# A selective scan with its gate fills moved by half a step and its matmul queue in single pieces

## The diff under test

In PE's queue of a slot there are now eight turns in place of four, each with one running sum and at most one other piece. The third fill of step T + 1 comes at turn 2, the first two fills of step T + 2 at turns 4 and 6 (before, all three fills of step T + 1 came in slot T, at quarters 0, 1 and 3). The transposes of `turn` are split in two, `turn_dtx` at turn 3 and `turn_bc` at turn 5. The matmuls for a block's step sizes move from the end of the slot to turn 3. ACT keeps its order within a slot. The preparation of blocks starts one slot earlier on PE, ACT and POOL; on DVE its four pieces stand in one slot, in place of two. The number of a fill is looked up in a table, `fill_of`.

```diff
@@ -278,12 +278,15 @@
     offset = lambda q: CH * (steps[q][1] - blocks[steps[q][3]][1])
 
 
-    done, n = {}, 0
+    fill_of, n = {}, 0
     for T in slots:
-        if valid(T + 1):
-            n += TILES
-            done[T + 1] = n
-        n += 2 * (T + 6 in first_of) + (T + 7 in first_of)
+        order = [(T + 1, 2)] if valid(T + 1) else []
+        order += [("dt", T + 7, 0), ("dt", T + 7, 1)] * (T + 7 in first_of) + [("rows", T + 8)] * (T + 8 in first_of)
+        order += [(T + 2, 0), (T + 2, 1)] if valid(T + 2) else []
+        for piece in order:
+            fill_of[piece] = n
+            n += 1
+    last_fill = lambda q: fill_of[q, 2] + 1
 
     with ExitStack() as ctx:
         sb = lambda name, shape, dt=F32: ctx.enter_context(nc.sbuf_tensor(name, shape, dt))
...
@@ -403,10 +408,10 @@
                                           start=True, stop=True)
                 mm.then_inc(filled, 1)
 
-            def turn(q):
-
-                k, c, b, n = steps[q]
-                off, x, half = offset(q), positions(n), slice(HALF * b, HALF * (b + 1))
+            def turn_dtx(q):
+
+                b, n = steps[q][2], steps[q][3]
+                off, half = offset(q), slice(HALF * b, HALF * (b + 1))
                 if q >= 2:
                     pe.wait_ge(r_done, NP * (q - 1))
                     pe.wait_ge(bc_copied, q - 1)
...
@@ -418,6 +423,12 @@
                 nc.tensor.matmul(ps_m[0:CH, q % 2, 0:EM], dtx[:, n % 2, b, at], s.ident[:, :], start=True, stop=True)
                 nc.tensor.matmul(ps_m[0:CH, q % 2, EM:E], dtx[half, n % 2, 2, at], s.ident[half, half],
                                  start=True, stop=True)
+
+            def turn_bc(q):
+
+                k, _, b, n = steps[q]
+                off, x, half = offset(q), positions(n), slice(HALF * b, HALF * (b + 1))
+                at = slice(off, off + CH)
                 bc, cols = ps_m[0:CH, q % 2, E:E + 2 * N], slice(2 * N * b, 2 * N * (b + 1))
                 nc.tensor.matmul(bc, x[:, b, at], s.x_bc[:, k % 2, b, cols], start=True, stop=False)
                 nc.tensor.matmul(bc, x[half, 2, at], s.x_bc[half, k % 2, 2, cols], start=False, stop=True).then_inc(turned, 1)
...
@@ -445,28 +456,29 @@
                                  s.ident[0:CH, 0:CH], start=True, stop=True).then_inc(y_back, 1)
 
             for T in slots:
-                for i in range(4):
-
-                    q, p = (T, 2 * i - 2) if i else (T - 1, NP - 2)
+                for i in range(NP):
+
+                    q, p = (T, i - 2) if i >= 2 else (T - 1, NP - 2 + i)
                     if valid(q):
                         running_sum(q, p)
-                        running_sum(q, p + 1)
                     if i == 0 and valid(T - 2):
                         turn_back(T - 2)
                     if i == 2 and valid(T + 1):
-                        turn(T + 1)
-                    elif valid(T + 1):
-                        decay_sums(T + 1, (0, 1, None, 2)[i])
-                if T + 6 in first_of:
-                    steps_of(first_of[T + 6], (0, 1))
-                    steps_of(first_of[T + 6], (2,))
-                if T + 7 in first_of:
-                    step_rows(first_of[T + 7])
+                        decay_sums(T + 1, 2)
+                    if i == 3 and T + 7 in first_of:
+                        steps_of(first_of[T + 7], (0, 1))
+                        steps_of(first_of[T + 7], (2,))
+                    if i == 3 and T + 8 in first_of:
+                        step_rows(first_of[T + 8])
+                    if i == 3 and valid(T + 1):
+                        turn_dtx(T + 1)
+                    if i in (4, 6) and valid(T + 2):
+                        decay_sums(T + 2, i // 2 - 2)
+                    if i == 5 and valid(T + 1):
+                        turn_bc(T + 1)
 
         @block.scalar
         def _(act):
-            fills = 0
-
             def banks_of(f):
 
                 act.wait_ge(filled, f + 1)
...
@@ -476,7 +488,7 @@
 
                 if j == 0 and q >= 3:
                     act.wait_ge(h_done, NP * (q - 2))
-                at = banks_of(done[q] - TILES + j)
+                at = banks_of(fill_of[q, j])
                 return nc.scalar.activation(
                     phi[0:CH, q % 3, :, 64 * j:64 * (j + 1)].rearrange("p n (g e) -> p g n e", e=DG),
                     ps_s[0:CH, at:at + 2, :].rearrange("p g (n e) -> p g n e", e=DG), ACT.Exp, scale=-1.0)
...
@@ -524,20 +536,17 @@
                 if valid(q):
                     decay_of(q, 0)
                     decay_of(q, 1)
-                if T + 4 in first_of:
-                    log_of(first_of[T + 4])
+                if T + 5 in first_of:
+                    log_of(first_of[T + 5])
                 if valid(q):
                     gate_of(q, 0).then_inc(taken, 1)
                     gate_of(q, 1).then_inc(taken, 1)
                     gate_of(q, 2).then_inc(gated, 1)
                     decay_of(q, 2).then_inc(taken, 1)
-                    fills = done[q]
-                if T + 6 in first_of:
-                    softplus(first_of[T + 6], fills)
-                    fills += 2
                 if T + 7 in first_of:
-                    copy_rows(first_of[T + 7], fills)
-                    fills += 1
+                    softplus(first_of[T + 7], fill_of["dt", T + 7, 0])
+                if T + 8 in first_of:
+                    copy_rows(first_of[T + 8], fill_of["rows", T + 8])
 
         @block.gpsimd
         def _(pool):
...
@@ -598,16 +607,14 @@
                 if valid(T - 1):
                     fold(T - 1, 1)
                     rest_of(T - 1)
-                if T + 5 in first_of:
-                    softplus(first_of[T + 5], 0)
-                if T + 3 in first_of:
-                    softplus(first_of[T + 3], 2)
+                if T + 6 in first_of:
+                    softplus(first_of[T + 6], 0)
+                    softplus(first_of[T + 6], 1)
+                if T + 4 in first_of:
+                    softplus(first_of[T + 4], 2)
+                    softplus(first_of[T + 4], 3)
                 if valid(T):
                     fold(T, 0)
-                if T + 5 in first_of:
-                    softplus(first_of[T + 5], 1)
-                if T + 3 in first_of:
-                    softplus(first_of[T + 3], 3)
                 if T > 6 and T % 3 == 0 and T < 25:
                     permute(T // 3 - 3)
             pool.wait_ge(y_row, Q)
...
@@ -667,7 +674,7 @@
 
                 b, g = steps[q][2], NP * q + p
                 if p == 0:
-                    dve.wait_ge(taken, done[q])
+                    dve.wait_ge(taken, last_fill(q))
                 dve.wait_ge(summed, g + 1)
                 for i, n in enumerate(pairs[p]):
                     ins = v_.scalar_tensor_tensor(hr[:, b, n, :], ps_sum[:, g % 2, i * E:(i + 1) * E],
...
@@ -700,21 +707,18 @@
             v_.memset(bcs[96:128, :, :], 1.0).then_inc(rows_set, 1)
             dve.wait_ge(rows_set, 2)
             for T in slots:
-                for i in range(4):
-                    q, p = (T, 2 * i - 4) if i >= 2 else (T - 1, 2 * i + 4)
-                    for j in range(2):
-                        if valid(q):
-                            states(q, p + j)
-                        if valid(T):
-                            inputs(T, 2 * i + j)
+                for i in range(NP):
+                    q, p = (T, i - 4) if i >= 4 else (T - 1, i + 4)
+                    if valid(q):
+                        states(q, p)
+                    if valid(T):
+                        inputs(T, i)
                     if i == 1 and valid(T - 2):
                         add_y(T - 2)
-                    if i == 3 and T + 3 in first_of:
-                        running_steps(first_of[T + 3], 0)
-                    if i < 2 and T + 2 in first_of:
-                        running_steps(first_of[T + 2], i + 1)
-                    if i == 2 and T + 2 in first_of:
-                        weighted_steps(first_of[T + 2])
+                    if i in (3, 4, 5) and T + 3 in first_of:
+                        running_steps(first_of[T + 3], i - 3)
+                    if i == 6 and T + 3 in first_of:
+                        weighted_steps(first_of[T + 3])
                 if valid(T + 1):
                     copy_bc(T + 1)
             dve.wait_ge(y_added, Q)
```

More of the change, by code:

```diff
@@ L345, in _ @@
             for k in (2, 3):
-                sp.wait_ge(filled, done[max(q for q in range(Q) if steps[q][0] == k - 2)])
+                last = max(q for q in range(Q) if steps[q][0] == k - 2)
+                sp.wait_ge(filled, last_fill(last))
+                sp.wait_ge(turned, last + 1)
                 for own, name in ((s.adiag, "adiag"), (s.x_bc, "x_bc"), (s.x_dt, "x_dt"), (s.wdt, "wdt")):
@@ L627, in running_steps @@
                     if n >= 2:
-                        dve.wait_ge(filled, done[last_step(n - 2)])
+                        dve.wait_ge(filled, last_fill(last_step(n - 2)))
```

## What the kernel has to compute

```python
dlt = jax.nn.softplus(dlt)
dA = dlt[..., None] * A_log[None, :, :, None, :]
phi = jnp.exp(-jnp.cumsum(dA, axis=3))
dbx = dlt[..., None] * jnp.swapaxes(b, 2, 3)[:, :, None] * xs[..., None]
h = phi * jnp.cumsum(dbx / (phi + 1e-12), axis=3)
y = jnp.einsum('bkdln,bknl->bkdl', h, c) + Ds[None, :, :, None]
```

## Baseline

| | before |
|---|---|
| median of 3 runs | 3383.17 us (3382.09 to 3385.25) |
| profiled execution, own time | 3380.55 us |
| its span | 3378.7 us |
| PE busy | 2795.4 us (83%) |
| DVE busy | 2255.3 us (67%) |
| ACT busy | 1805.3 us (53%) |
| POOL busy | 1481.4 us (44%) |
| mean granted clock of PE | 0.823 |

### Profiler output for the unedited kernel

The page is one execution under the profiler, slowest core; times in us unless marked ns, Lnnn a source line. Parts: engine busy times, 40 slices in busy tenths (PEclk is TensorE's granted clock), DMA queues, the critical chain, the costliest instruction groups (busy, mean ns, idle before and its releaser), DMA issues. The chain is left out here.

```text
span 3378.7 us, 29792 instructions
## 1 busy us (share of the span) xinstructions
PE 2795.4 (83%) x8914; PEld 1411.2 (42%) x8914; DVE 2255.3 (67%) x5825; ACT 1805.3 (53%) x1826; POOL 1481.4 (44%) x955
## 2 busy tenths in 40 slices
PE   6688888888888888888888888888888868658996
PEld 3233334333333333333433333343333334338992
DVE  7477776676677777777776666677776646955336
ACT  2555555555566655556655555566555526442336
POOL 0355554544555554555554545555555434610001
PEclk9787788778788887888887787788877779878997
DMA  1000000000000000000000000000000010010210
GB/s 44 0 1 8 15 14 8 1 1 29 0 1 1 1 1 1 1 7 0 8 5 13 5 5 7 8 7 8 7 0 1 0 44 21 0 28 1 58 33 25
DMA packets 14469, 35.19 MB, mean 10 GB/s; under 512 B 3221, under 2 KB 9933, under 8 KB 13642
## 3 DMA queue, kind: packets, MB, share of 16 engines
q1 hardware_dynamic: 13682, 31.76, 3.4%
q0 software_dynamic: 464, 1.48, 0.1%
q10 hardware_dynamic: 168, 0.06, 0.0%
HBM read 27.82 MB, written 5.48 MB: 10 GB/s over the span
## 5 line engine op out<-in xcount | busy, mean ns | idle before, releaser
L433 PE MATMUL n_ps_sum<-n_hr,s_tri 128*128 128x384 f32 (+1 forms) x2432 | 1236.4, 631 | 261.6 <-DVE n_hr L673 261.3
L673 DVE SCALAR_TENSOR_TENSOR n_hr<-n_ps_sum,n_bcs,n_phi 128x192 f32<-128x192 f32 x2432 | 896.0, 410 | 375.4 <-PE n_ps_sum L433 371.9
L662 DVE SCALAR_TENSOR_TENSOR n_hr<-n_wgt,n_bcs,n_ps_m 127x192 f32<-127x192 f32 x2432 | 888.2, 407 | 308.8 <-ACT n_wgt L489 308.8
L480 ACT ACTIVATE n_phi<-n_ps_s 127x1024 f32<-127x1024 f32 x456 | 466.6, 1023 | 885.0 <-PE n_ps_s L380 883.3
L433 PEld LDWEIGHTS n_ps_sum<-n_hr,s_tri 128*128 128x128 f32 (+1 forms) x2432 | 475.0, 225 | 984.9 <-DVE n_hr L662 464.9
L380 PE MATMUL n_ps_s<-s_adiag,n_cum 32*127 32x512 f32 x1824 | 642.5, 789 | 52.2 <-ACT n_wgt L489 32.8
L558 POOL TENSOR_TENSOR n_quarter<-n_quarter,n_hr 127x768 f32<-127x768 f32 x152 | 274.7, 1807 | 935.5 <-DVE n_hr L673 935.5
L489 ACT ACTIVATE n_wgt<-n_ps_s,s_eps 127x1024 f32<-127x1024 f32 x456 | 491.2, 1111 | 208.2 <-PE n_ps_s L380 195.6
L555 POOL TENSOR_TENSOR n_quarter<-n_hr 127x768 f32<-127x768 f32 x152 | 275.2, 1811 | 308.6 <-DVE n_hr L673 292.0
L380 PEld LDWEIGHTS n_ps_s<-s_adiag,n_cum 32*127 32x127 f32 x1824 | 167.3, 225 | 310.0 <-issue 236.9
L559 POOL TENSOR_TENSOR n_quarter<-n_quarter,n_hr 127x768 f32<-127x768 f32 x152 | 286.1, 1882 | 11.9
(11 more groups left out here) (219 smaller groups left out, 3007.5 us busy)
## 6 DMA issues: line engine op xcount, KB each, us to landing
s_tw<-in_tw SPq DMA_DIRECT2D x8, 648.0 KB, 4.8
n_xs<-n_xb SPq DMA_DIRECT2D x6, 576.0 KB, 2.8
p_ti<-in_ti SPq DMA_DIRECT2D x8, 432.0 KB, 4.1
n_xb<-n_xs SPq DMA_DIRECT2D x6, 571.5 KB, 4.7
s_low<-n_xs SPq DMA_DIRECT2D x4, 571.5 KB, 4.1
f_x<-in_x SPq DMA_DIRECT2D x2, 864.0 KB, 8.2
g_x<-in_x SPq DMA_DIRECT2D x2, 864.0 KB, 11.7
c_x<-in_x SPq DMA_DIRECT2D x2, 864.0 KB, 7.6
```

Source lines behind the costliest of these rows:

```text
L433: nc.tensor.matmul(ps_sum[:, g % 2, 0:2 * E], s.tri[0:rows, k % 2, :], hr[0:rows, b, n0:n0 + 2, :].rearrange("p n e -> p (n e)"), start=Tr ...
L480: return nc.scalar.activation(phi[0:CH, q % 3, :, 64 * j:64 * (j + 1)].rearrange("p n (g e) -> p g n e", e=DG), ps_s[0:CH, at:at + 2, :].r ...
L662: ins = v_.scalar_tensor_tensor(hr[0:CH, b, n, :], wgt[0:CH, q % 2, n, :], bcs[0:CH, q % 3, n:n + 1], ps_m[0:CH, q % 2, 0:E], ALU.mult, AL ...
L673: ins = v_.scalar_tensor_tensor(hr[:, b, n, :], ps_sum[:, g % 2, i * E:(i + 1) * E], bcs[:, q % 3, N + n:N + n + 1], phi[:, q % 3, n, :], ...
```

## Timing with the edit

Change in run time: -1.6%.

| | before | after |
|---|---|---|
| median | 3384.21 us (4 runs, 3382.09 to 3391.0) | 3329.82 us (4 runs, 3326.84 to 3333.85) |
| profiled execution, own time | 3380.55 us | 3333.85 us |
| its span | 3378.7 us | 3332.0 us |
| PE / DVE / ACT busy | 2795.4 / 2255.3 / 1805.3 us | 2875.3 / 2277.6 / 1803.2 us |
| mean granted clock | 0.823 | 0.813 |

The ratio is 0.9837, with a 95% interval of 0.9817 to 0.9856: 1.6% faster, where 8.8% was forecast. The measured 3330 us lie above the forecast's range of 2985 to 3235 us.

The account below looks back on a forecast made before the run. DVE runs the loop, held up by waits for gates and running sums. Per step 2.05 us off, 0.5 on, 0.4 off for the clock: about 1.95 us for 152 steps, 296 us, so 3383 becomes 3087 us, range 2985 to 3235.

Parts of the forecast that it names:

- The gates are done before DVE asks: In each step, third fill at the first quarter, other two half a step ahead of ACT: DVE's 2.05 us wait goes.
- PE without the gap should hold the upper clock more of the time: On PE in each step: this shortens DVE's second wait, for the running sums, by 0.4 us.
- Half a microsecond of new waiting for the sums: In mid step PE, with a fill or transpose behind each single sum, falls behind DVE: 0.5 us added per step.
- PE's wait for ACT's banks at a block's start: PE still waits there, some 3 us fifteen times, now in mid step; the sum gives it no term.

## Afterwards

### Why the prediction was wrong

The forecast was 3087 us, with a range of 2985 to 3235; the kernel took 3330 us. The sum for each of 152 steps was: 2.05 us off for DVE's wait for the gates, 0.5 on for PE falling behind in mid step, 0.4 off for a better clock. The direction was right; the size was not, and it failed with its reason.

- **The gates are done before DVE asks: right.** That wait went from 170.3 us to nothing in the stretch at 1000 to 2400 us.
- **"PE without the gap should hold the upper clock more of the time": this is the step that failed.** The sum has this as 0.4 us off each step, and nothing came off: the mean granted clock went from 0.823 to 0.813, and the time at half clock in the scan from 973 to 1000 us. The gap at the gates was one reason for the clock's falls and not the only one: in slots without block preparation 15 falls before became none after. But each block's preparation starves PE at three other places (DVE's scans, ACT's logarithm ahead of the gates, and PE's own matmul groups for the step sizes), and after the change a spell at half clock followed nearly every one of them and lasted 15.2 us on average, against 8.2 us before.
- **Half a microsecond of new waiting for the sums: too small.** This wait grew from 2.25 to 4.35 us a step in that stretch (359.1 us over 82.6 steps), and 282 of the 359 us lie in spells at half clock. The order of single pieces, one sum and then one other piece, is not to blame at full clock: steps without half-clock time took 13.0 us, 13.3 us before. At half clock PE is busy without a gap, a sum takes 1.65 us where it took 0.91 and a fill 2.08 where it took 1.13, and in the spell looked at DVE, busy for 6.9 us of 17.1, waits.
- **PE's wait for ACT's banks at a block's start was seen, but as a plain wait** of some 3 us, and it is in no term of the sum. A wait of PE here costs the half clock behind it as well: with ACT's logarithm moved behind the gates, so that PE lost a wait of 2.4 us once per block, two steps together went from 34.5 to 25.0 us, and the kernel from 3330 to 3158 us, 6.4 us for each of 27 blocks.

The main cause of the measured outcome: the saved wait came back as waiting for running sums on a PE at half clock, with spells that start at the block preparation. In the stretch at 1000 to 2400 us DVE's waits for gates and sums fell by 107 us at full clock and rose by 110 us at half clock. Three runs bear it out. Moving the logarithm alone, with PE's queue untouched, took the kernel to 3158 us (0.931 of before, with 690 us of the scan at half clock in place of 1000). Setting the two matmul groups for the step sizes apart alone took it to 3136 us (0.925, 611 us); this also put two sums back to back there, so it does not show the wait's part by itself. And with one running sum of each step issued twice, work that does nothing but keep PE's array occupied, it took 3222 us (0.952, 471 us at half clock), against 3330 us for the change as it stands.

The 1.6% that were gained were not to be had from the moved fills alone. With the fills moved but the sums again in pairs the kernel took 3412 us (1.004 of before): then DVE waits 150 us in that stretch for the result rows that PE transposes back, where it waits 27 us with single pieces. Single pieces without the moved fills were not tried, nor the fills moved without the earlier block preparation. Nor is it settled why spells last longer after the change than before: single pieces are part of it, since a doubled sum cuts 15.2 us to 8.1 us (471 us in 58 spells), but with the sums in pairs they were still of 12.4 us.

### What to carry to other kernels

Here the clock did not follow when one wait was taken away, because PE still stood at others. So before counting on the clock, list all places where PE stands, once per block as well as once per step, and look at the granted clock behind each. Price a short stand of a busy PE by the step that follows it, not by its own length; here 2.4 us cost 9.5 in the block shown and 6.4 on average. To see how much a kernel can lose that way, compare its steps at full clock with its mean step (13.0 and 16.8 us here) before changing the order of anything; take off what steps with extra work need at any clock (17.3 us here, once per block). And when a matmul is moved, look at what now stands next to each other in PE's queue: a pair of sums that arises by the way can bring the clock back sooner and be taken for the effect of the move.

### What the runs showed of the hardware

- PE can be busy in every record and stay at half clock: 17 us, all five windows busy from end to end, at a granted clock of 0.50. It came back behind back-to-back sums of 128 by 128, not during the mix of single sums and fills of 32 by 127; such a pair ran within the 6 us before 65 of the 66 rises of the changed kernel. The Trainium skill, page "TensorE: Matmul & The Clock Gate", section "Part 1: The HAM clock gate", says that the throttled state is the default and that activity releases it. The runs agree in part: added sums cut the time at half clock from 1000 to 471 us, but in the 17 us above PE was active without a gap and the clock stayed at 0.50. Which property of the work counts is not settled by these runs.
- More work on PE made the kernel faster: 152 sums added, 3222 us for 3330. In that kernel a whole step with DVE's scans ran at 1.00 (17.27 us), where the same kind of step had a clock of 0.82 without the doubled sum and took 17.32 us: that step is bound by DVE, and the clock gave it nothing.
- The Trainium skill, page "TensorE: Matmul & The Clock Gate", section "A second HAM failure mode: psum-queue depth-cycling", tells of a kernel whose small idle times between groups of matmuls made the clock swing between its two levels. The trace agrees: 66 falls to 0.50 in a scan of 2531 us of the changed kernel. PE stood for 2.38 us just ahead of the fall at 1247.1 us shown here, and in the kernel with the doubled sum for 1.33 us (1263.54 to 1264.87) around the one at 1264.25.
